# Graph attention on eight cores: node loads, groups and finishing steps re-ordered

## The edit

- The node blocks are loaded and scored by lists (`SCORE_AT`, `LOAD_AT`) in place of a formula: blocks 14 and 15 are loaded ahead of chunks 25 and 26 (before: 21 and 22), block 12 ahead of 19 (17), block 11 ahead of 17 (16), blocks 5, 6, 8 and 9 ahead of 4, 5, 10 and 11 (5, 8, 12 and 13). The weights `W_b` are loaded after chunk 6 (15). Block 0's load moves from ScalarE's queue to SyncE's, ahead of the first chunk.
- The groups are (1, 1, 2, 3, 3, 2, 2, 2) in place of (1, 1, 2, 2, 2, 2, 3, 3), and the maxima are spread at chunks 1, 3, 6, 12, 18, 21, 26 in place of 1, 3, 6, 10, 14, 18, 23. The last group and the stretch of split halves have two blocks in place of three.
- In the last group, ScalarE multiplies half 1's sums by the factor behind mask 29 (the last chunk of half 0), in place of behind the group's first mask.
- The factor is one more column of the power that computes the weights of the group's first block.
- At the end, row tile 6 is normalised on VectorE and no longer on ScalarE, the projection of tile 3 comes after the first finished tile of half 1, and the last step of tile 3 in VectorE's order after the first sum of half 1.
- Each engine reads its flag register inside its own program; SyncE does so ahead of its wait for the stores.

```diff
-SEG_BLOCKS = (1, 1, 2, 2, 2, 2, 3, 3)
+SEG_BLOCKS = (1, 1, 2, 3, 3, 2, 2, 2)
 SEGS = len(SEG_BLOCKS)
 SEG_START = tuple(sum(SEG_BLOCKS[:s]) for s in range(SEGS + 1))
-LAST_BLOCKS = 3
+LAST_BLOCKS = 2
...
+SECOND_OPENED = {AT[(SEG_START[s], 1)]: s for s in range(1, SEGS)}
...
-SOURCE_SLOT, BIAS_SLOT, SUM_SLOT, FOLD_SLOT, GUARD_SLOT = 6, 19, 9, 25, 27
-ROW_LOADS_AFTER = 15
+SOURCE_SLOT, BIAS_SLOT, FOLD_SLOT, TOTAL_SLOT, GUARD_SLOT = 6, 12, 26, 28, 29
+ADD_AT = (None,) + tuple(min(q + 8, 20) for q in range(1, 11)) + (20, 22, 23, 26, 26)
+ROW_LOADS_AFTER = 6
...
-def score_slot(q):
-
-
-    s = segment_of(q)
-    first, slots = AT[(SEG_START[s - 1], 0)], 2 * SEG_BLOCKS[s - 1]
-    return first + max(0, slots - 3 - (s == SEGS - 1) - (SEG_START[s + 1] - 1 - q))
-
-
-def top_slot(s):
-
-    return score_slot(SEG_START[s + 1] - 1)
-
-
-
-
-SPREAD_AT = (None, 1, 3, 6, 10, 14, 18, 23)
-SPREAD_BANK = (0, 0, 1, 4, 5, 6, 7, 2)
+
+
+SCORE_AT = (None, 0, 2, 2, 4, 4, 5, 9, 10, 11, 16, 17, 19, 20, 24, 25)
+LOAD_AT = SCORE_AT[:NB - 2] + (25, 26)
+
+
+
+
+SPREAD_AT = (None, 1, 3, 6, 12, 18, 21, 26)
+SPREAD_BANK = (0, 0, 1, 4, 5, 6, 3, 7)
 SPREADS = {n: s for s, n in enumerate(SPREAD_AT) if s}
 
-TOTAL_PIECES = ((6, 0, SIDE - E1), (7, SIDE - E1, 2 * (SIDE - E1)), (5, 2 * (SIDE - E1), D))
-SCORED_IN = {n: [q for q in range(1, NB) if score_slot(q) == n] for n in range(NCH)}
-TOP_STARTS = {top_slot(s): s for s in range(1, SEGS)}
+TOTAL_PIECES = ((4, 0, SIDE - E1), (5, SIDE - E1, 2 * (SIDE - E1)), (6, 2 * (SIDE - E1), D))
+SCORED_IN = {n: [q for q in range(1, NB) if SCORE_AT[q] == n] for n in range(NCH)}
+LOADED_AT = {n: [q for q in range(1, NB) if LOAD_AT[q] == n] for n in range(NCH)}
+TOP_STARTS = {SCORE_AT[SEG_START[s + 1] - 1]: s for s in range(1, SEGS)}
...
+        def e_cols(b):
+
+            first = b * JT + segment_of(b)
+            return slice(first, first + JT)
+
+        def rescale(s):
+            first = e_cols(SEG_START[s]).start - 1
+            return slice(first, first + 1)
...
-            return IT <= r < RT - 1
+            return IT <= r < RT - 2
...
+            load_nodes(0)
             for n, (b, h) in enumerate(CHUNKS):
                 if n:
-                    for q in SCORED_IN[n]:
+                    for q in LOADED_AT[n]:
...
             store(sp, fast, RT - 1, RT, stored)
             sp.wait_ge(flag_set, 1)
+            again = sp.value_load(flag[0:1, 0:1], min_val=0, max_val=1)
             sp.wait_ge(stored, 16 * 4)
-            with general_path(sp, ahead, "general_sp"):
+            with general_path(sp, ahead, "general_sp", again):
...
-                nc.gpsimd.tensor_tensor(rescale[:, s:s + 1], euler[:, 0:1], top_drop[:, s:s + 1], ALU.pow)\
-                  .then_inc(rescale_set, 1)
                 pool.wait_ge(above_set, s)
                 for b in range(SEG_START[s], SEG_START[s + 1]):
-                    of_block = slice(b * JT, (b + 1) * JT)
-                    nc.gpsimd.tensor_tensor(e[:, of_block], euler[:, :], above[:, of_block], ALU.pow).then_inc(e_set, 1)
+                    with_factor = b == SEG_START[s]
+                    cols = slice(e_cols(b).start - with_factor, e_cols(b).stop)
+                    nc.gpsimd.tensor_tensor(e[:, cols], euler[:, 0:JT + with_factor], above[:, cols], ALU.pow).then_inc(e_set, 1)
...
             def rescale_high(s):
 
-                act.wait_ge(rescale_set, s)
+                act.wait_ge(e_set, SEG_START[s] + 1)
                 act.wait_ge(mm_done, block_done(SEG_START[s] - 1))
+                if s == SEGS - 1:
+                    act.wait_ge(prior_set, len(TOTAL_PIECES))
                 for r in range(IT, RT):
-                    nc.scalar.activation(bank(r)[:, 0:E1], bank(r)[:, 0:E1], ACT.Copy, scale=rescale[:, s:s + 1])\
+                    nc.scalar.activation(bank(r)[:, 0:E1], bank(r)[:, 0:E1], ACT.Copy, scale=e[:, rescale(s)])\
...
-            act.dma_start(x_all[:, 0:JT, :], x_nodes[0].rearrange("p (t d) -> p t d", t=JT)).then_inc(x_in[0], 16)
...
-                if n in OPENED and b and b in SEG_START:
-                    rescale_high(segment_of(b))
+                if n + 1 in SECOND_OPENED:
+                    rescale_high(SECOND_OPENED[n + 1])
...
-                nc.vector.tensor_tensor(top_drop[:, s:s + 1], top[:, s - 1:s], top[:, s:s + 1], ALU.subtract).then_inc(drop_set, 1)
-                nc.vector.tensor_scalar(above[:, tiles], s_dst[:, tiles], top[:, s:s + 1], log(SCALE), ALU.subtract, ALU.add)\
+                weights = slice(e_cols(SEG_START[s]).start, e_cols(SEG_START[s + 1] - 1).stop)
+                nc.vector.tensor_tensor(above[:, rescale(s)], top[:, s - 1:s], top[:, s:s + 1], ALU.subtract).then_inc(drop_set, 1)
+                nc.vector.tensor_scalar(above[:, weights], s_dst[:, tiles], top[:, s:s + 1], log(SCALE), ALU.subtract, ALU.add)\
                   .then_inc(above_set, 1)
...
-                if 1 <= n - SUM_SLOT < NB:
-                    add_block(n - SUM_SLOT)
+                for q in range(1, NB):
+                    if ADD_AT[q] == n:
+                        add_block(q)
+                if n == FOLD_SLOT:
+                    fold()
+                if n == TOTAL_SLOT:
+                    keep_prior()
                 if n == GUARD_SLOT:
                     guard_parts()
-                if n == FOLD_SLOT:
-                    fold()
-                if n == FOLD_SLOT + 2:
-                    keep_prior()
...
-            for r in range(IT):
+            for r in range(IT - 1):
...
                 if r == IT:
+                    end_of(dve, fast, IT - 1)
+                    normalise_dve(dve, fast, IT - 2)
+                elif r == IT + 1:
                     normalise_dve(dve, fast, IT - 1)
-                if r >= IT + 2:
+                else:
                     end_of(dve, fast, r - 2)
             end_of(dve, fast, RT - 2)
             end_of(dve, fast, RT - 1)
+            normalise_dve(dve, fast, RT - 2)
             rows_held()
             normalise_dve(dve, fast, RT - 1)
             raise_flag()
...
-                pe.wait_ge(rescaled[1], IT * (SEGS - 1))
+                pe.wait_ge(rescaled[1], IT * (SEGS - 2))
...
-                    if n >= NCH - LAST_BLOCKS and i == IT - 1 and not last_block:
-                        between_chunks(JT * (n - (NCH - LAST_BLOCKS)) + t)
+                    if n >= NCH - LAST_BLOCKS and i == IT - 1 and t < JT // (1 + last_block):
+                        between_steps(JT * (n - (NCH - LAST_BLOCKS)) + t)
...
-            def between_chunks(step):
+            def between_steps(step):
 
                 if step == 0:
                     pe.wait_ge(consts_in, 16)
-                if 0 <= step - PROJECT_STEP < IT:
-                    project(pe, fast, step - PROJECT_STEP)
                 if 0 <= step - TRANSPOSE_STEP < IT:
                     transpose_sums(pe, fast, step - TRANSPOSE_STEP)
+                if 0 <= step - PROJECT_STEP < IT - 1:
+                    project(pe, fast, step - PROJECT_STEP)
 
             def between_tiles(i):
+
+                if i == 0:
+                    project(pe, fast, IT - 1)
```

More of the change, by code:

```diff
@@ L125, in build @@
         s_src = sb("s_src", [P, RT])
-        e = sb("e", [P, NT])
+        e = sb("e", [P, NT + SEGS - 1])
         top_part = sb("top_part", [P, SEGS])
@@ L129, in build @@
         shift = sb("shift", [P, 1])
[L130 to L133, removed]
+        above = sb("above", [P, NT + SEGS - 1])
+        euler = sb("euler", [P, JT + 1])
         guard = sb("guard", [P, G_ROWS])
@@ L163, in build @@
         shift_set, above_set, drop_set = sem("shift_set"), sem("above_set"), sem("drop_set")
-        e_set, rescale_set = sem("e_set"), sem("rescale_set")
+        e_set = sem("e_set")
         den_hi_set, den_set, hi_set, g_set = sem("den_hi_set"), sem("den_set"), sem("hi_set"), sem("g_set")
@@ L302, in general_path @@
         @contextmanager
-        def general_path(engine, ahead, name):
-            again = engine.value_load(flag[0:1, 0:1], min_val=0, max_val=1)
+        def general_path(engine, ahead, name, again):
             engine.br_cond(again == 0, name, block.end_bb).branch_hint(ahead)
@@ L332, in _ @@
                         sp.dma_start(raw[:, 0, at], adjT[b, h, :, at]).then_inc(raw0_in[part], 16)
-                    for q in SCORED_IN[0]:
+                    for q in LOADED_AT[0]:
                         load_nodes(q)
@@ L386, in _ @@
             pool.wait_ge(flag_set, 1)
-            with general_path(pool, ahead, "general_pool"):
+            again = pool.value_load(flag[0:1, 0:1], min_val=0, max_val=1)
+            with general_path(pool, ahead, "general_pool", again):
                 for h in range(HALVES):
@@ L410, in high @@
                 for t in range(JT):
-                    j = b * JT + t
-                    nc.scalar.activation(g_slot(b)[:, t, 0, 0:D], x_all[:, j, :], ACT.Copy, scale=e[:, j:j + 1])\
+                    at = e_cols(b).start + t
```

(40 more changed lines are left out.)

## The program it belongs to

```python
H = X @ W_fc + b_fc
s_src = H @ w_att[:d]
s_dst = H @ w_att[d:]
scores = s_src[:, None] + s_dst[None, :] + b_att
scores = where(A > 0, scores, NEG_INF)
out = layernorm(X + softmax(scores, axis=1) @ H)      # eps 1e-5, no affine
```

## Baseline

| what | value |
|---|---|
| median of 3 runs | 164.76 us (164.64 to 166.04) |
| profiled execution, its own time | 163.97 us |
| its span, slowest core | 162.2 us |
| TensorE matmul busy | 140.5 us (87%) |
| VectorE / ScalarE / GpSimd busy | 115.0 / 109.7 / 33.5 us |
| granted TensorE clock of that core | 0.98 |

### Its profile

One profiled execution on the slowest core, in us unless ns is written; L12 is line 12 of the kernel. 1 busy time (PEld: TensorE's weight loads), 2 busy tenths in 40 slices (PEclk: granted clock), 3 DMA queues, 4 the chain that ended last, 5 costly groups with the idle time before them and its releaser, 6 DMA issues.

```text
span 162.2 us, 3266 instructions; the slowest of 8 cores (160.9 to 162.2 us)
## 1 busy us (share of the span) xinstructions
PE 140.5 (87%) x1175; PEld 118.3 (73%) x1175; DVE 115.0 (71%) x404; ACT 109.7 (68%) x169; POOL 33.5 (21%) x58
## 2 busy tenths in 40 slices
PE   6397877959799989997998699999999999999920
PEld 5286765848588868885886588878888888887710
DVE  0247888292829596999799969999979664375760
ACT  3006749379967995999197949968899996700430
POOL 2000030140060008000700074000960000142260
PEclk9999997899999999999999999999999999999996
DMA  3899999999999999999999999999999940000323
GB/s 88 183 335 328 351 311 344 331 362 327 318 381 321 326 352 347 333 309 332 325 323 327 312 350 339 366 325 331 335 356 335 346 196 4 4 0 0 131 77 61
DMA packets 8082, 43.88 MB, mean 271 GB/s; under 512 B 896, under 2 KB 1408, under 8 KB 4096
## 3 DMA queue, kind: packets, MB, share of 16 engines
q1 hardware_dynamic: 7920, 43.13, 80.2%
q10 hardware_dynamic: 144, 0.52, 1.1%
HBM read 42.60 MB, written 1.05 MB: 269 GB/s over the span
## 4 chain that ended last, share of the span: by engine, by line
DMA 34%; PE 32%; ACT 12%; DVE 7%; issue 6%; POOL 3%; SPq 3%; ACTq 0%
DMA raw<-in_adjT 34%; PE banks L751 27%; ACT mask L429 8%; PE banks L241 3%; ACT G L412 2%; DVE G L520 2%; ACT banks L420 2%; DVE junk_dve L481 2%; SPq L316 1%; POOL rstd L271 1%; PE banks L226 1%; PE banks L737 1%; DVE y L251 1%; POOL e L380 1%; DVE stats L256 1%
## 5 line engine op out<-in xcount | busy, mean ns | idle before, releaser
L751 PE MATMUL banks<-G,mask 128*128 128x257 f16 x1024 | 119.2, 275 | 5.7 <-ACT mask L429 4.5
L751 PEld LDWEIGHTS banks<-G,mask 128*128 128x128 f16 x1024 | 99.6, 98 | 22.7 <-issue 6.1
L429 ACT ACTIVATE mask<-raw,step_bias 128x1024 f16<-128x1024 int32 x62 | 67.2, 1143 | 3.9 <-DMA raw<-in_adjT 3.7
L412 ACT ACTIVATE G<-x_all,e 128x256 f16<-128x256 f32 x64 | 27.2, 501 | 15.4 <-issue 8.8
L520 DVE SCALAR_TENSOR_TENSOR G<-x_all,e,G 128x256 f16<-128x256 f32 x64 | 26.7, 480 | 7.2 <-ACT G L412 7.2
L375 POOL TENSOR_TENSOR rescale<-euler,top_drop 128x1 f32<-128x1 f32 x7 | 6.5, 924 | 93.2 <-DVE top_drop L504 93.2
L481 DVE CUSTOM_DVE_ANT_0 junk_dve<-x_all,wd 128x256 bf16<-128x256 f32 x60 | 21.7, 422 | 0.0
L380 POOL TENSOR_TENSOR e<-euler,above 128x4 f32<-128x4 f32 x15 | 18.7, 1263 | 0.0
L528 DVE TENSOR_SCALAR banks<-banks,rescale 128x257 f32<-128x257 f32 x28 | 11.7, 485 | 8.8 <-PE banks L751 7.7
L547 DVE TENSOR_TENSOR xsum<-xsum,x_all 128x1024 f32<-128x1024 f32 x14 | 17.1, 1220 | 0.0
L420 ACT ACTIVATE banks<-banks,rescale 128x257 f32<-128x257 f32 x28 | 10.7, 438 | 1.6 <-PE banks L751 1.6
(11 more groups left out here) (65 smaller groups left out, 73.6 us busy)
## 6 DMA issues: line engine op xcount, KB each, us to landing
raw<-in_adjT SPq DMA_DIRECT2D x31, 1024.0 KB, 16.1
x_all<-in_x_nodes SPq DMA_DIRECT2D x15, 512.0 KB, 17.2
raw<-in_adjT SPq DMA_DIRECT2D x2, 512.0 KB, 9.0
x_all<-in_x_nodes ACTq DMA_DIRECT2D x1, 512.0 KB, 5.3
out<-y SPq DMA_DIRECT2D x1, 512.0 KB, 2.8
row_consts<-in_W_b SPq DMA_DIRECT2D x1, 384.5 KB, 14.8
out<-y SPq DMA_DIRECT2D x1, 256.0 KB, 3.9
out<-y SPq DMA_DIRECT2D x2, 128.0 KB, 2.8
```

Of the source, the lines that this page charges most:

```text
L412: nc.scalar.activation(g_slot(b)[:, t, 0, 0:D], x_all[:, j, :], ACT.Copy, scale=e[:, j:j + 1])\
L429: nc.scalar.activation(mask[:, n % MSK, at], raw[:, n % RAW, at], ACT.Sigmoid, bias=step_bias[:, 0:1], scale=200.0).then_inc(mask_set, 1)
L751: return nc.tensor.matmul(bank(h * IT + i)[:, 0:E1], mask[:, n % MSK, at:at + P], g_slot(b)[:, t, part, 0:E1], start=(b == 0 and t == 0 an ...
```

## A guess before measuring

TensorE was taken to bound the kernel from the first product on, with loads running close beside it. The terms 0.88 + 0.3 + 0.35 + 0.5 - 0.8 gave 1.2 us less, 163.5 us, range 161.9 to 165.2 us.

## Measured

The edit hardly moved the run time (-0.45%).

The changed kernel takes 163.99 us (median of 20 runs, 163.29 to 165.04) against 164.75 us (164.19 to 166.04): a ratio of 0.9955, interval 0.9935 to 0.9974. It is faster by about half a per cent, clear of the noise, and under the 1% that the forecast called faster. What they show is where time was won and where it was given back.

What follows compares the result with a forecast made beforehand.

Steps and rivals of the forecast that it cites:

- a shorter end: Behind half 1's products: GpSimd's chain loses one mean shift, 0.35 us, and SyncE's register read moves ahead, 0.5 us.
- the price of the denser finish: Behind half 1's first finished tile: a projection and tile 3's last steps, 1.5 us, partly fit VectorE's gaps; 0.8 us added.
- the register read of SyncE: At the program's end: the read moves ahead of the wait for the stores, estimated to save 0.5 us.
- 2.8 of the 4.4 us: From last normalisation (157.84 us) to span's end (162.2 us): the store was taken to explain some 2.8 us.
- both mask waits: TensorE's waits for the adjacency, 0.56 us at 87.8 us and 0.32 us at 107.9 us, expected gone: 0.88 us.
- slack of chunks 5 and 11: Earlier loads of blocks 5, 6, 8, 9 and W_b were said to use up this slack, priced at nothing.
- waits for a maximum: TensorE's waits for a new maximum's diagonal, 1.17 and 1.37 us: no gain expected, though one spread goes.
- The factor's power: In a new group's chain: the factor's own power, 0.55 us, leaves; 0.3 us counted where TensorE waits for that chain.
- 0.35 us removed: At the end: GpSimd's chain loses one mean shift, 0.27 us, with its gap 0.35 us.
- strongest way to be slower: Mask 31 on ScalarE comes late behind two transposes, TensorE waits, and both halves' finishes collide: 166.8 us.

Runs made afterwards that it cites:

- three variants of the changed kernel: Changed kernel with SyncE's read put back (ratio 1.0024), VectorE's tile 3 and 2 work cut to 8 columns (0.9906), or W_b loaded late (0.9962).

## Review

### Why the prediction was right, and where its terms were not

The forecast was 163.5 us, 1.2 us less than before, from shorter waits of TensorE, a shorter chain of a new group, and a shorter end, less the price of the denser finish. Measured were 0.76 us less. Direction and rough size were right, but the sum is made up otherwise: the gain from waits was counted too high and the price of the finish too low, while the read was counted too low. That the total came near is in part luck. Times of single cores below are those of the slowest core of one execution of each kernel; half 1's first sum is VectorE's first step on a tile of that half that TensorE has finished.

**The main cause of the gain is the register read of SyncE, counted as 0.5 us.** With nothing but this read moved ahead of its wait for the stores, the kernel before fell to a ratio of 0.9964 (0.9933 to 0.9996); with nothing but the read put back, the changed kernel rose to 1.0024 (0.9990 to 1.0057). In the traces the program ends 1.6 us after the wait for the last store before and 0.7 us after it in the changed kernel: 0.86 to 0.87 us less, on every core. The forecast gave the store 2.8 of the 4.4 us behind the last normalisation. The 1.6 us that this leaves were right; the guess that 0.5 us of them are the read was low, and the read's own rows, 458 ns and two register steps, 0.75 us from start to end, would have come closer. Why nothing else takes its place is seen there too: the other four engines had made the same read from 157.9 us on, while the store was on its way (to 160.5 us).

The Trainium skill ("DMA: Bandwidth & Descriptors", section "Latency and other measured facts") gives a floor of about 600 ns for such a register load. The load here took 457 to 480 ns on every core of all six kernels that were profiled, so the measurement decides; with its register steps the whole read took about 0.75 us.

**"I take both mask waits as gone, 0.88 us": true of the waits, wrong of the time.** Chunks 17 and 22 wait no more, but chunks 10 and 11 now wait 0.84 and 0.73 us, behind loads that were moved forward. This is the step that failed: that the earlier blocks 5, 6, 8 and 9 and `W_b` "use up slack of chunks 5 and 11, which I price at nothing". On the slowest cores TensorE waits 5.6 us between 40 and 130 us before and 6.0 us after; over the eight cores its waits from the first product to half 1's first finished tile are 11.6 us before and 11.5 us after in the mean. With `W_b` loaded late again, the wait at chunk 10 went on all eight cores and that at chunk 17 came back on seven, and the ratio stayed (0.9962 for 0.9955). So chunk 10's wait is shown to come from `W_b`; that chunk 11's comes from the earlier blocks was not tried. The loads fill the DMA engines in both kernels. In these stretches (start:end, length, busy us and instructions of PE, PEld, DVE, ACT, POOL; granted clock, DMA share, GB/s) of the kernel before

```profile
40.00:70.00 30.00, 28.18 (x251) 24.18 (x250) 21.97 (x83) 25.48 (x40) 6.14 (x6) 1.00 1.01 337
70.00:100.00 30.00, 26.90 (x237) 22.65 (x235) 26.93 (x88) 23.28 (x36) 8.09 (x7) 1.00 1.00 330
```

and of the changed one

```profile
40.00:70.00 30.00, 25.96 (x228) 21.82 (x226) 20.80 (x80) 23.62 (x36) 3.16 (x3) 1.00 1.00 337
70.00:100.00 30.00, 28.84 (x258) 24.75 (x257) 26.83 (x76) 23.86 (x36) 5.68 (x5) 1.00 1.00 335
```

the DMA share is 1.00 to 1.01 throughout; TensorE works 2.2 us less in the first stretch and 1.9 us more in the second. That the order of a full stream can't lower the sum of such waits is argued from this and from the one shift that was tried; other orders were not.

**"Of the waits for a maximum I expect nothing": right on the slowest cores.** They sum to 4.4 us from 40 to 130 us before and after, in four waits each time. In the mean of the eight cores they fell from 4.7 to 3.8 us.

**The factor's power, counted as 0.3 us: too much.** TensorE's wait at chunk 4, for the chain of the group that begins there, was 1.66 us before and 1.52 us after on the slowest cores, and on four of the eight cores it was longer after, 2.2 to 2.5 us. The engine that was relieved, GpSimd, comes last in none of TensorE's other waits.

**The finish: 0.8 us added, 0.35 us removed, so 0.45 us; it cost 0.96 us.** From the first sum of half 1 to the end of the last normalisation VectorE took 9.50 us before (148.34 to 157.84) and 10.46 us after (148.32 to 158.78), and on every one of the eight cores it is 9.50 to 9.54 us before and 10.44 to 10.46 us after. The guess that part of the added work fits into VectorE's gaps was wrong: with tile 3's last step, and tile 2's normalisation, cut to 8 of 256 columns, this stretch fell by 0.66 us to 9.80 us, the whole of what VectorE saved. Moreover on the slowest core the first sum starts no sooner (148.32 us) although TensorE has finished the tile 1.0 us earlier, since VectorE is then still at tile 2.

The forecast's strongest way to be slower, mask 31 behind two transposes, did not come true: no wait for it stands in TensorE's timeline. Its second half, the two finishes colliding, did.

On the slowest cores the books close: the first sum 0.02 us earlier, the finish 0.96 us longer, the rest up to the end 1.0 us shorter (4.3 to 3.3 us), of which 0.86 us are the read. But that is a pair whose spans differ by 0.1 us, while the medians differ by 0.76 us. The finish and the read are the same on every core; what differs between executions is when the first sum of half 1 starts. In the mean of the eight cores that is 147.9 us before and 147.7 us after in this pair; in the later session it is 150.2 us in the kernel before with the read alone moved, and 149.2 to 149.3 us in three variants of the changed kernel. By these single executions the new order reaches that point 0.2 to 0.9 us sooner, and the denser finish takes 0.95 us back. Over many runs the net of all but the read is nothing that can be measured: with the read put back the changed kernel stood at +0.24% to the kernel before, with an interval of -0.1% to +0.57%.

### What to carry to other kernels

Look behind the last store: here the 0.86 us that SyncE spent on a register read after its wait for the stores were paid in full on every core, and a read that needs nothing of the stores belongs ahead of the wait. Where the DMA engines are full and the consumer runs close behind, a load that is moved back lets another go ahead: price the chunks that lose slack as carefully as those that gain it. When a finish is hidden under fewer products, look at which engine it moves to and whether its gaps lie where the work now falls. And read waits on all cores: the slowest one alone showed 5.6 and 6.0 us from 40 to 130 us, where the mean of eight fell from 7.5 to 6.1 us.

### What the runs showed of the hardware

The read of one flag by SyncE took 457 to 480 ns, on the core shown 458 ns, then 186 ns and 24 ns for two register steps, 0.74 to 0.78 us in all with the gaps. That is as much as the whole change was worth. A power on 5 columns on GpSimd, factor and weights together, stands in the chain of the changed kernel with 1.19 us; before, the factor's own (0.55 us) and the weights' (0.99 us) stood there one after the other.

TensorE's granted clock fell to its lower level, 1.2 GHz, for a time ahead of 45 us on 27 of 32 cores with the new order (the changed kernel and three variants) and on 2 of 16 with the old. On the slowest core of the changed kernel it fell behind a wait of 3.07 us, and chunk 2's products took 5.37 us there, for 3.73 us at 2.4 GHz.
